# Gated cross-attention and a ternary feed-forward on one core: the PSUM banks, slots and order of the front stages rearranged, with the first weight quantised on GpSimd

**Profiler page.** One profiled execution on the slowest core, in us unless ns is written; L12 is line 12 of the kernel. 1 busy time (PEld: TensorE's weight loads), 2 busy tenths in 40 slices (PEclk: granted clock), 3 DMA queues, 4 the chain that ended last, 5 costly groups with the idle time before them and its releaser, 6 DMA issues.

```text
span 153.5 us, 1963 instructions
## 1 busy us (share of the span) xinstructions
PE 95.3 (62%) x536; PEld 60.6 (39%) x540; DVE 125.8 (82%) x287; ACT 107.7 (70%) x185; POOL 82.0 (53%) x122
## 2 busy tenths in 40 slices
PE   0029978739898897499787011006757056896991
PEld 0028757617673533385432010002224022554690
DVE  6055587998967948194999999799999999999993
ACT  3447754241588689999888989999999969990000
POOL 7443816935265975402006950899640945688550
PEclk9999999955999999559999655555699655569999
DMA  4999960056000000000000000003900335236943
GB/s 121 386 392 291 392 232 3 4 104 169 0 2 2 0 4 0 0 0 0 0 2 4 0 0 0 0 0 79 196 0 0 68 96 122 55 68 155 250 148 137
DMA packets 23388, 13.38 MB, mean 87 GB/s; under 512 B 15561, under 2 KB 22865, under 8 KB 23378
## 3 DMA queue, kind: packets, MB, share of 16 engines
q1 hardware_dynamic: 23360, 13.26, 30.1%
q10 hardware_dynamic: 18, 0.01, 0.0%
HBM read 7.48 MB, written 2.10 MB: 62 GB/s over the span
## 4 chain that ended last, share of the span: by engine, by line
DVE 29%; issue 12%; POOL 7%; ACT 1%; PE 1%; DVEq 1%; POOLq 0%
DVE amax L1007 9%; DVE hy L1002 8%; POOL x_all L447 4%; DVE hy L990 3%; DVE x_all L1044 3%; POOL rstd_h L452 1%; POOL x_c L425 1%; DVE x_all L910 1%; DVE a L1031 1%; DVE m_st L916 1%; ACT probs L550 1%; DVE cl L1014 1%; PE ps_f L722 1%; POOL f L399 1%; DVE q2T L1036 1%
## 5 line engine op out<-in xcount | busy, mean ns | idle before, releaser
L753 PE MATMUL ps_z<-w1T,qT 128*128 128x512 bf16 x60 | 19.8, 409 | 5.2 <-ACT hg L567 3.8
L458 POOL TENSOR_SCALAR q<-hy,c 128x1024 f16<-128x1024 f32 x16 | 18.0, 1122 | 9.1 <-DVE c L1016 8.0
L1002 DVE SCALAR_TENSOR_TENSOR hy<-hy,rstd_h,lnb 128x1024 f32<-128x1024 f32 x16 | 19.7, 1278 | 2.0 <-POOL rstd_h L452 2.0
L567 ACT ACTIVATE hg<-ps_z,a 128x1024 f32<-128x1024 f32 x16 | 17.6, 1112 | 3.9 <-PE ps_z L754 3.8
L990 DVE SCALAR_TENSOR_TENSOR hy<-hg,nmu,lng 128x1024 f32<-128x1024 f32 x16 | 19.7, 1274 | 0.1
L586 ACT ACTIVATE junk<-hg,nmu 128x1024 bf16<-128x1024 f32 x16 | 18.2, 1137 | 2.0 <-DVE nmu L979 2.0
L1007 DVE TENSOR_REDUCE amax<-hy 128x1 f32<-128x1024 f32 x16 | 18.6, 1207 | 0.0
L452 POOL TENSOR_TENSOR rstd_h<-ve_h,power_g 128x4 f32<-128x4 f32 (+1 forms) x5 | 7.3, 1467 | 20.2 <-DVE ve_h L997 20.2
L572 ACT ACTIVATE hg<-hg 128x1024 f32<-128x1024 f32 x16 | 16.7, 1044 | 0.0
L592 ACT ACTIVATE junk<-hy 128x1024 bf16<-128x1024 f32 x16 | 16.7, 1042 | 0.0
L783 PE MATMUL ps_o<-w2T,q2T 128*128 128x256 bf16 x56 | 9.8, 333 | 10.0 <-DVE x_all L1044 8.1
(11 more groups left out here) (150 smaller groups left out, 258.6 us busy)
## 6 DMA issues: line engine op xcount, KB each, us to landing
hy<-in_L_ffn_w_dram SPq DMA_DIRECT2D x2, 1024.0 KB, 6.9
x_all<-in_x_dram SPq DMA_DIRECT2D x4, 512.0 KB, 10.1
ctx_all<-in_ctx_dram SPq DMA_DIRECT2D x4, 512.0 KB, 8.6
out_dram<-x_all SPq DMA_DIRECT2D x8, 256.0 KB, 2.2
lng<-in_L_ffn_ln_g_dram SPq DMA_DIRECT2D x1, 512.0 KB, 6.6
lnb<-in_L_ffn_ln_b_dram SPq DMA_DIRECT2D x1, 512.0 KB, 8.1
q2T<-q SPq DMA_TRANSPOSE x12, 2.8
b_rows<-b_part SPq DMA_DIRECT2D x9, 2.0 KB
```

What stands on the lines that cost most here:

```text
L458: pool.tensor_scalar(q2[:, t % QR, :], hy[:, t % RING, :], c2[:, t:t + 1], MAGIC, ALU.mult, ALU.add)\
L567: act.activation(hg[:, t % RING, :], ps_z[:, 2 * zb:2 * zb + 2, :].rearrange("p b f -> p (b f)"), ACT.Silu, scale=a1[:, t:t + 1]).then_inc ...
L753: pe.matmul(z, qT[:, t % RING, c, :], w1T[:, c, h * HALF:(h + 1) * HALF], start=(c == 0), stop=False)
L1002: dve.scalar_tensor_tensor(out=hy[:, t % RING, :], in0=hy[:, t % RING, :], scalar=rstd_h[:, t:t + 1], in1=lnb[:, :], op0=ALU.mult, op1=ALU ...
```

**Starting point.**

| | before |
|---|---|
| time, median of 3 runs | 156.78 us (155.94 to 156.99) |
| profiled execution's own time, span | 155.36 us, 153.5 us |
| VectorE (DVE) busy | 125.8 us (82%) x287 |
| ScalarE (ACT) busy | 107.7 us (70%) x185 |
| TensorE (PE) busy | 95.3 us (62%) x536 |
| GpSimd (POOL) busy | 82.0 us (53%) x122 |
| VectorE busy in the window from 0 to 10, 10 to 20, 20 to 30 us | 4.82, 4.54, 8.72 us |
| the same from 30 to 40, 40 to 50, 50 to 60, 60 to 70 us | 9.33, 7.65, 7.52, 6.29 us |
| the same from 80 to 140 us, six windows of 10 us | 9.86, 8.98, 10.00, 9.93, 9.86, 9.83 us |

**Reference program.**

```python
# x, ctx: (16, 128, 256); w1: (1024, 256); w2: (256, 1024); all float32
def bitlinear158(x, w, b):
    xq = act_quant(rms_norm(x))        # per row: 127 / max|row|, round to int8 levels
    wq = weight_quant(w)               # 1 / mean|w|, round to -1, 0, 1
    return jnp.einsum('bsd,od->bso', xq, wq) + b

def xattn(h, ctx, mask):               # scores = h ctx^T / 16, masked, softmax, times ctx
    ...

def ffn(x):
    h = jax.nn.silu(bitlinear158(x, w1, b1))
    h = jax.nn.gelu(h, approximate=False)
    h = layer_norm(h, ln_g, ln_b)
    return bitlinear158(h, w2, b2)

x = x + tanh(g_xattn[0]) * xattn(layernorm(x), ctx, mask)
return x + tanh(g_ffn[0]) * ffn(layernorm(x))
```

**Patch.**

- Each group gets two PSUM banks of its own (`pairs`), except that the last one takes group 0's again. Turns of groups 0 and 1 alternate with an inner-product bank. The first four inner products, instead of the first three, use one buffer.
- x_c, qT, rT and r_part have a slot for each of the 16 tiles instead of a ring of eight. To make room, q2 and q2T lie in xcT.
- w1 is rounded, clipped and converted on GpSimd, in three operations for each half like w2, and turned by two DMA transposes instead of 16 turns on TensorE and a copy on VectorE.
- x1 of group 1 is centred on GpSimd (those of groups 2 and 3 already were).
- x and the context of group 0 are loaded ahead of the weights, and every engine's list has a new order: turns of groups 1 and 2 earlier, group 2's attention ahead of the first inner products' Silu, part of `residual` later on GpSimd.
- The first four results have a bank each instead of half of one bank.

```diff
+ZB = 4
...
-        w1T = sb("w1T", [P, DC, F], BF16)
+        w1T = sb("w1T", [P, FC * DC, P], BF16)
+        w1_cols = w1T[:, :, :].rearrange("p (k c) o -> p c k o", c=DC)
...
-        x_c = sb("x_c", [P, RING, D])
+        x_c = sb("x_c", [P, B, D])
         x1_c = x_c
         xcT = sb("xcT", [P, RING, 4, P])
         probs = sb("probs", [P, RING, P])
         probsT = sb("probsT", [P, RING, P])
         q1 = sb("q1", [P, RING, D], F16)
-        qT = sb("qT", [P, RING, DC, P], BF16)
...
-        q2 = sb("q2", [P, QR, F], F16)
-        q2T = sb("q2T", [P, QR, FC, P], F16)
+        q2 = xcT[:, 0:RING // 2, :, :].rearrange("p a b c -> p (a b c)").bitcast(F16).rearrange("p (q f) -> p q f", q=QR)
+        q2T = xcT[:, RING // 2:RING, :, :].rearrange("p a b c -> p (a b c)").bitcast(F16)\
+            .rearrange("p (q k s) -> p q k s", q=QR, k=FC)
...
         ps_z = bank("ps_z", [P, 4, HALF])
         ps_o = bank("ps_o", [P, 512])
         ps_f = bank("ps_f", [P, 3, 512])
-        ps_w = ps_z[:, 0:2, :].rearrange("p b f -> p (b f)").bitcast(BF16)
-        def front_bank(n, i):
-            if n == 1:
-                return (ps_z[:, 2, :], ps_z[:, 3, :], ps_o[:, :])[i]
-            return ps_f[:, i, :]
+        pairs = ((ps_f[:, 0, :], ps_f[:, 1, :]), (ps_f[:, 2, :], ps_o[:, :]), (ps_z[:, 2, :], ps_z[:, 3, :]),
+                 (ps_f[:, 0, :], ps_f[:, 1, :]))
+        ps_sums = ps_z[:, 3, 0:2]
+        def turn_bank(t):
+            if t < 2 * GT and t % 2:
+                return ps_z[:, t // GT, :]
+            return pairs[t // GT][0]
         def ps_scores(n):
-            return front_bank(n, 2).rearrange("p (t m) -> p t m", t=GT)
+            return pairs[n][1].rearrange("p (t m) -> p t m", t=GT)
         def ps_probs(n):
-            return front_bank(n, 0).rearrange("p (t s) -> p t s", t=GT)
+            return pairs[n][0].rearrange("p (t s) -> p t s", t=GT)
         def ps_value(t):
-            return front_bank(t // GT, 1 + t % GT // 2)[:, t % 2 * D:(t % 2 + 1) * D]
+            return pairs[t // GT][t % GT // 2][:, t % 2 * D:(t % 2 + 1) * D]
         def ps_turned(n):
-            return front_bank(n, 0).bitcast(F16).rearrange("p (t c s) -> p t c s", t=GT, c=DC)
+            return pairs[n][0].bitcast(F16).rearrange("p (t c s) -> p t c s", t=GT, c=DC)
         def ps_inverse(n):
-            return front_bank(n, 1)[:, 0:GT * P // 2].bitcast(BF16).rearrange("p (t s) -> p t s", t=GT)
+            return pairs[n][1][:, 0:GT * P // 2].bitcast(BF16).rearrange("p (t s) -> p t s", t=GT)
         def z_buffer(t):
-            return 0 if t < 3 else t % 2
+            return 0 if t < ZB else (t - ZB + 1) % 2
         def z_before(t):
-            if t < 3:
+            if t < ZB:
                 return t - 1
-            return t - 2 if t > 3 else None
+            return None if t == ZB else ZB - 1 if t == ZB + 1 else t - 2
...
-            def turn_w2():
-                sp.wait_ge(s_w2q, 2)
-                for c in range(DC):
-                    sp.dma_start_transpose(w2T[:, :, c * P:(c + 1) * P], w2_q[:, c, :]).then_inc(s_w2T, 16)
+            def turn_w1(h):
+                sp.wait_ge(s_wq[0], h + 1)
+                sp.dma_start_transpose(w1T[:, h * FC:(h + 1) * FC, :],
+                                       w1_q[:, h * GT:(h + 1) * GT, :].rearrange("p a b -> p (a b)")).then_inc(s_wT[0], 16)
+            def turn_w2(c):
+                sp.wait_ge(s_wq[1], c + 1)
...
@@ -316,25 +321,28 @@
                 sp.wait_ge(s_out, b)
                 sp.dma_start(out_t[:, a:b, :], x_all[:, a:b, :]).then_inc(st_out, 16)
+            load_x(0)
+            load_x(1)
+            load_ctx(0)
+            load_gates()
             load_w1()
-            load_x(0)
             load_w2()
-            load_ctx(0)
-            load_x(1)
+            load_x(2)
+            load_ctx(1)
+            load_x(3)
+            load_ctx(2)
+            load_ctx(3)
             load_b2()
-            load_x(2)
-            load_x(3)
-            load_ctx(1)
-            load_gates()
+            bias_rows()
             load_ln()
-            load_ctx(2)
...
-            def ternary_w2():
-                pool.wait_ge(s_wunit, 2)
-                for h in range(2):
-                    pool.tensor_scalar(w2_in[:, h, :], w2_in[:, h, :], winv[:, 1:2], ROUND32, ALU.mult, ALU.add)\
-                        .then_inc(s_w2r, 1)
-                for h in range(2):
-                    pool.wait_ge(s_w2r, h + 1)
-                    pool.tensor_scalar(w2_in[:, h, :], w2_in[:, h, :], ROUND32 + 1.0, ROUND32 - 1.0, ALU.min, ALU.max)\
-                        .then_inc(s_w2r, 1)
-                for h in range(2):
-                    pool.wait_ge(s_w2r, h + 3)
-                    pool.tensor_scalar(w2_q[:, h, :], w2_in[:, h, :], -ROUND32, 1.0, ALU.add, ALU.mult).then_inc(s_w2q, 1)
+            def w_half(i, h):
+                if i == 0:
+                    return w1_in[:, h * GT:(h + 1) * GT, :].rearrange("p a b -> p (a b)")
+                return w2_in[:, h, :]
+            def round_w(i, h):
+                pool.wait_ge(s_wunit, i + 1)
+                pool.tensor_scalar(w_half(i, h), w_half(i, h), winv[:, i:i + 1], ROUND32, ALU.mult, ALU.add)\
+                    .then_inc(s_wround[i], 1)
+            def clip_w(i, h):
+                pool.wait_ge(s_wround[i], h + 1)
+                pool.tensor_scalar(w_half(i, h), w_half(i, h), ROUND32 + 1.0, ROUND32 - 1.0, ALU.min, ALU.max)\
+                    .then_inc(s_wclip[i], 1)
+            def ternary(i, h):
+                pool.wait_ge(s_wclip[i], h + 1)
+                to = w1_q[:, h * GT:(h + 1) * GT, :].rearrange("p a b -> p (a b)") if i == 0 else w2_q[:, h, :]
+                pool.tensor_scalar(to, w_half(i, h), -ROUND32, 1.0, ALU.add, ALU.mult).then_inc(s_wq[i], 1)
             def residual(n):
...
             def quantise2(t):
                 pool.wait_ge(s_c2, batch_of(t) + 1)
-                if t >= QR:
+                if t < QR:
+                    pool.wait_ge(s_sc, B)
+                else:
                     pool.wait_ge(turned[t % QR], t // QR * 16)
                 pool.tensor_scalar(q2[:, t % QR, :], hy[:, t % RING, :], c2[:, t:t + 1], MAGIC, ALU.mult, ALU.add)\
...
@@ -467,44 +480,58 @@
             bias_parts()
             centre_x(0)
             power_x(0)
+            power_x(1)
             centre_x(1)
-            power_x(1)
+            round_w(0, 0)
+            round_w(0, 1)
+            clip_w(0, 0)
+            clip_w(0, 1)
+            centre_x(2)
+            centre_x(3)
             power_x(2)
-            ternary_w2()
+            power_x(3)
             power_x1(0)
+            ternary(0, 0)
+            ternary(0, 1)
             inverse_parts(0)
-            centre_x(2)
+            round_w(1, 0)
+            gated_b2()
+            round_w(1, 1)
+            clip_w(1, 0)
+            clip_w(1, 1)
+            ternary(1, 0)
+            ternary(1, 1)
+            residual(0)
             power_x1(1)
-            power_x(3)
-            gated_b2()
+            centre_x1(1)
+            centre_x1(2)
             inverse_parts(1)
-            residual(0)
-            centre_x(3)
-            centre_x1(2)
             power_x1(2)
             inverse_parts(2)
             residual(1)
             power_h(0)
             centre_x1(3)
-            residual(2)
             power_x1(3)
-            residual(3)
-            power_h(1)
-            inverse_parts(3)
             for t in range(0, 4):
                 quantise2(t)
+            inverse_parts(3)
+            power_y(0)
+            power_h(1)
             power_h(2)
-            power_y(0)
-            for t in range(4, 9):
+            residual(2)
+            for t in range(4, 8):
                 quantise2(t)
             power_h(3)
             power_h(4)
             power_y(1)
+            for t in range(8, 12):
+                quantise2(t)
             power_y(2)
-            for t in range(9, 16):
+            power_y(3)
+            for t in range(12, 16):
                 quantise2(t)
-            power_y(3)
             power_y(4)
+            residual(3)
...
-            def round_w1():
-                act.wait_ge(s_zero, 1)
-                act.wait_ge(s_wunit, 1)
-                for h in range(2):
-                    act.activation(w_half(0, h), w_half(0, h), ACT.Identity, scale=winv[:, 0:1],
-                                   bias=round_c[:, 0:1]).then_inc(s_wround, 1)
...
+            tanh_gates()
+            for t in range(0, 4):
+                copy_xc(t)
             abs_weights(0)
             abs_weights(1)
             for t in range(0, 4):
-                copy_xc(t)
-            round_w1()
-            for t in range(0, 4):
                 softmax(t)
-            tanh_gates()
             copy_probs(0)
-            for t in range(4, 8):
+            for t in range(4, 12):
                 copy_xc(t)
             for t in range(4, 8):
                 softmax(t)
```

(291 more changed lines are left out.)

91 lines of the change are left out of this document (33 added, 58 removed).

**Predicted.** VectorE was taken to bound the kernel: first layer norm at about 54 us, then 88 us less 0.9 us, a span near 142 us and time near 144 us; with 2 us kept back, 146 us, range 139 to 154 us.

**Effect.** The edit saved 4.9% of the run time.

The kernel after takes 150.14 us, the median of 4 runs (148.42 to 151.81), against 156.88 us (155.94 to 157.21). The ratio is 0.951, with a 95% interval from 0.941 to 0.960. Ratios and intervals in this document compare only the fast executions of each kernel (of these four, those of 149.64 and 148.42 us), which is why 0.951 is not 150.14 over 156.88. In a second measurement, beside the first experiments, the same kernel took 149.73 us (148.03 to 149.87) against 155.82 us, a ratio of 0.963 (0.951 to 0.975). The first profile of the kernel after is of an execution of 150.65 us, in the upper half of its runs; so the second profile, of an execution of 149.60 us, is read beside it.

What follows compares the result with a forecast made beforehand.

Steps and rivals of the forecast that it cites:

- what the forecast held back: 2 us added for ScalarE's equal shift, six more GpSimd operations that slow VectorE, and group 3's residual last on GpSimd.
- 3.6 us less work on VectorE, all on its path: Clip and copy of w1 (2.5 us) and four centrings of group 1 (about 1.1 us) leave VectorE's path.
- The first softmax 5 us earlier: Start of the kernel: loading x and the context first starts the softmax, at 20.5 us before, some 5 us earlier.
- The first Silu at about 35 us: Front stages: with banks for group 2, its attention skips waiting for group 0's turned levels; Silu moves from 44.2 us.
- The first layer norm at 54 us: End of front stages: about 39 us of VectorE work plus some 15 us of waits, instead of after 64.7 us.
- 88 us from there, less 0.9 us: First layer norm to end: 88 us of nearly full VectorE work, less 0.9 us for group 3's score maximum moved ahead.
- The way to no gain, w1's new path: Front stages: late GpSimd conversion (30 us) and DMA transposes queued until 45 us leave the first Silu no earlier; 158 us.
- The last residual at the end: End of the kernel: group 3's residual stands last on GpSimd, one reason for the 2 us kept back.

Runs made afterwards that it cites:

- the first experiments: The first four of eight follow-up kernels, run beside the kernel before at a median of 155.82 us; one was the kernel after, unchanged, at 149.73 us.

**Why the prediction had the sign and too large a size.**

**Outcome.** The kernel became faster by 6.7 us, from 156.88 to 150.14 us (ratio 0.951, interval 0.941 to 0.960; 0.963 in a second measurement). The forecast was 146 us, 10.8 us less than before, with a range of 139 to 154 us. The direction and the range held; the size was over by 4 us. It was not over by more because of what the forecast held back: its first layer norm was 7.9 us too early (6.4 us in the second profile), the rest of the span was right within 0.3 us, and 3 us were added at the end (2 us kept back, and about 1 us in rounding, since 54 and 87.1 us make a span of 141.1 us and, with the 1.9 us between span and time, 143 us and not 144 us). Below, a figure in brackets is that of a second profile of the kernel after.

**The main cause: less waiting, with hardly less work.** VectorE bounds the kernel, and its busy time fell by 1.6 us in one profile of the kernel after and by 0.7 us in another (125.8, then 124.2 and 125.1 us), while its idle time fell by 3.0 and 5.1 us (27.7, then 24.7 and 22.6 us). Two parts of the change go together in it:

- The loads. With the weights loaded first again, and nothing else of the change undone, the kernel took 154.03 us beside 155.84 us for the kernel before (ratio 0.982, interval 0.970 to 0.994). So one half to two thirds of the gain is lost without x and the context loaded ahead of the weights (0.982 against 0.963 and 0.951; a wide estimate, as the intervals are). The profile shows how: the first softmax moved from 19.2 (18.8) to 23.5 us, the first layer norm from 61.9 (60.4) to 65.3 us, and nothing downstream made it up. That is not the loads' share taken alone. With the new lists and the old loads the first softmax is 2.9 us later than in the kernel before, which had it at 20.5 us, so a part of what the loads give only repays what the new lists ask for; the new loads with the old lists were not tried.
- The overlap of the groups between the first softmax and the first layer norm. This stretch took 44.6 us before and 42.7 (41.6) us after, at the same VectorE work of 34.2 us. With the old order of the loads it still took 41.9 us, so it does not come from them. The wait of 3.4 us for the first four Gelus is gone. Behind this stretch, up to the end, VectorE's idle time fell by another 1.7 (2.1) us; 1.0 us of that is the wait for the last group's scores, whose maximum now runs ahead of the first norms.

How the second part divides between the banks, the slots and the order was not separated and stays open. One piece of it was tried alone: in the kernel before, with the first Gelus ahead of the Silus of tiles 4 and 5 and the last group's read-out ahead of inner products 6 and 7, the first layer norm came 2.3 us earlier and the kernel was 1.5% slower (158.06 us). The next Gelus came 2.6 us later, as ScalarE idled 4.0 us instead of 1.4 us for inner products behind a read-out that TensorE made at half its clock (3.78 us against 1.99 us). This piece of the new order is no gain by itself.

**"3.6 us less work on VectorE, all on its path": wrong.** Given back (4.0 us more busy time by the page, 129.1 against 125.1 us), this work cost 1.6 us in time (151.32 against 149.73 us; the intervals of the two overlap), and the stretch that holds it was 42.95 us long at 4.5 us more work, against 42.7 (41.6) us. It stood where VectorE had idle time. What was off the path was counted as on it. Besides, part of it came back: 16 quantisations took 7.2 us instead of 4.5 us, since eight of them now ran beside GpSimd's work (2.54 and 2.40 us for four, against 1.11 us), while the centring of the first group took 1.6 us less, being no longer beside GpSimd's conversion of w2.

**"The first softmax 5 us earlier": mis-sized, it was 1.3 (1.7) us.** Before the first softmax stand x, the context, the turns and scores of four tiles on TensorE, and, in the new lists, the sums of the weights. The step counted the first. x came early, and VectorE's wait for it fell from 8.8 to 0.6 us. But the first turn also needs the context, third in the queue, and started at 10.35 us against 11.66 us; the softmax followed it by 8.9 us in both kernels (9.7 us in the second profile), so it came earlier by just as much. VectorE's wait of 9.3 us for the weight sums is that same path seen from VectorE, as TensorE forms them behind the last score; they add 0.9 us of their own. With the context moved ahead of the second group's x, the first turn started at 7.5 us, but the softmax only at 17.6 us: the turns and scores took 1.2 us longer, and ScalarE had then only just read w2.

**"The first Silu at about 35 us": it was 42.1 us, against 44.2 us before.** The step took the bank for what held group 2's attention, and the first inner product to be free once that ran early. But the first inner product needs group 0's turned levels. VectorE copied them at 38.03 us, and at 35.80 us in the kernel before, since the copy now stands behind the score maxima of groups 1 and 2, for which VectorE idled 1.5 and 0.7 us. The first inner product began at 38.97 us, and ScalarE idled for it ahead of the Silu. The 2.1 us come from what stood between that copy and the inner product before: the copy of w1 and the turns of group 2.

**"The first layer norm at 54 us": it was 61.9 (60.4) us.** VectorE's work ahead of it was forecast at 39 us and was 42.2 us (8.02 and 34.16 us in the two stretches). The sum itself was off: the kernel before has 44.0 us there, and less 3.6 us that is 40.4 us. The score maximum of the last group, taken off behind the first layer norm, was not added ahead of it (0.9 us), and the slowed quantisations and small operations, less the faster centring, make the rest. The waits were forecast at 15 us, and were 19.8 (18.2) us, after 21.1 us in the kernel before. This is the larger error, and 11.2 (10.8) us of it stand ahead of the first softmax, as much as before (10.8 us).

**"88 us from there, less 0.9 us": right.** From the first layer norm to the end it took 88.35 us before, and 86.96 and 87.33 us after, against 87.1 us in the forecast.

**The way to no gain, w1's new path, did not come to pass.** GpSimd wrote the last of w1's ternary values at 32.3 us, as that path had it, but the DMA transposes were issued at once, from 31.32 us on, and did not stand behind the loads. The first inner product began at 38.97 us and had waited for the turned levels from VectorE, not for w1. The timelines of SyncE and TensorE in the kernel after:

```profile
31.32 2.69 SPq L298 DMA_TRANSPOSE w1T<-w_q  x2
...
38.97 0.59 PE L760 MATMUL ps_z<-w1T,qT 128*128 128x512 bf16 x2 [0.34 <-DVE qT L970]
```

**The last residual at the end** was named as a loss, and the 1 us was there (3.3 us from the last copy to the last sum, against 2.3 us). Moved forward, the kernel took 151.27 us and was no faster: it then ran beside VectorE's multiply-adds, which took 1.3 us longer, and TensorE's clock came back late in that execution.

**What to carry to other kernels.**

Ask of every removed operation whether its engine had idle time in that stretch: 4.0 us of work given back to an engine that was busy for 85% of the span cost 1.6 us, while a first softmax that came 3.9 to 4.7 us later cost 3.0 to 4.3 us. Where an engine's list has several waits in a row for loads, moving one load forward only shows the next wait; list what all must land before the first step of the chain, and forecast by the last of them. A wait is named after what ended it: look also at what the releasing engine did meanwhile, since most of the 9.3 us for the sums of the weights was turns and scores. And when work is moved in time, look at what it will then run beside on the neighbouring engine.

**What the runs showed of the hardware that I had not expected.**

- GpSimd and VectorE slow each other. Four quantisations of 256 columns took 1.11 us, and 2.54 us beside GpSimd's additions; four multiply-adds of 1024 columns took 4.86 us, and 6.18 us beside them. GpSimd's eight additions took 7.49 us there, and 2.79 us for four otherwise. Even one tiny operation can stand for long. In the kernel before, a product of 128x4 elements, which takes 0.15 us otherwise, took 2.42 us beside four additions:

```profile
87.88 2.42 DVE L950 TENSOR_TENSOR nm<-amax,f 128x4 f32<-128x4 f32 x1
...
87.50 2.77 POOL L447 TENSOR_TENSOR x_all<-x_all,b2g 128x256 f32<-128x256 f32 x4
```

  The Trainium skill (SBUF — State Buffer, "SBUF: two separate sides") says that the two share one pair of ports under an exclusive lock, held for a whole instruction, when VectorE's instruction is in a two-port mode, or has two inputs in SBUF while GpSimd's reads SBUF. That the multiply-adds and the small product, with two inputs in SBUF, were slowed, and row maxima beside the same additions were not (4.59 us for four), agrees with it. No run here shows the lock itself, nor the mode of the quantisations.
- The same program has a start that varies. The first turn came at 10.35 us in one profile and at 9.10 us in another, and the first layer norm 1.6 us apart, with the context landed at 10.1 and 8.9 us. Such a difference is as large as what some of the experiments were to find.
- TensorE's clock at the end differs from execution to execution. Products of eight matmuls took 1.87 us at a granted clock of 0.50 (1.2 GHz) and 1.03 us at 1.00 (2.4 GHz). TensorE had been busy for only 3.2 and 3.4 us of the two windows of 10 us from 110 to 130 us (4.4 and 3.8 us in the second profile). The clock was back by 131.5 us in the second profile of the kernel after, and only between 135 and 137 us in the first. The windows of the first:

```profile
133.00:135.20 2.20, 2.14 (x10) 1.17 (x11) 2.18 (x5) 0.00 (x0) 2.10 (x3) 0.50 1.03 194
137.00:139.00 2.00, 2.00 (x25) 1.60 (x25) 1.54 (x7) 0.00 (x0) 1.18 (x2) 1.00 0.25 78
```

and of the second:

```profile
126.20:130.20 4.00, 3.95 (x18) 2.19 (x18) 3.96 (x7) 0.36 (x2) 3.63 (x5) 0.50 0.39 71
131.40:133.90 2.50, 2.41 (x19) 1.64 (x20) 2.47 (x6) 0.24 (x1) 2.40 (x3) 1.00 1.04 195
```
